# A graph-attention layer with layer norm: products one slot sooner, variance moved to ScalarE

**Trace summary.** The page is one execution under the profiler, slowest core; times in us unless marked ns, Lnnn a source line. Parts: engine busy times, 40 slices in busy tenths (PEclk is TensorE's granted clock), DMA queues, the critical chain, the costliest instruction groups (busy, mean ns, idle before and its releaser), DMA issues.

```text
span 256.7 us, 4391 instructions
## 1 busy us (share of the span) xinstructions
PE 198.7 (77%) x1140; PEld 161.3 (63%) x1140; DVE 181.3 (71%) x850; ACT 176.5 (69%) x358; POOL 133.0 (52%) x159
## 2 busy tenths in 40 slices
PE   0999994539857987996998886967677799589970
PEld 0888883438646766785687674755565577377750
DVE  5345453293388558967996895689559969979981
ACT  1367988555765959497969877777777777427682
POOL 7910001002873778388858867770785078777100
PEclk9999999795995997999799999899999889979996
DMA  6999999999999999999999999999999633334313
GB/s 268 428 443 391 416 436 420 429 440 424 419 418 403 414 416 406 411 424 403 412 408 423 417 417 413 419 418 410 420 409 417 276 131 97 100 90 114 89 63 107
DMA packets 15291, 88.94 MB, mean 346 GB/s; under 512 B 3315, under 2 KB 7555, under 8 KB 10144
## 3 DMA queue, kind: packets, MB, share of 16 engines
q1 hardware_dynamic: 9936, 75.76, 71.6%
q0 software_dynamic: 5184, 12.86, 14.0%
q10 hardware_dynamic: 144, 0.02, 0.0%
HBM read 84.26 MB, written 8.42 MB: 361 GB/s over the span
## 4 chain that ended last, share of the span: by engine, by line
DMA 50%; DVE 15%; issue 11%; PE 10%; ACT 6%; POOL 5%; SPq 1%; POOLq 0%; ACTq 0%; DVEq 0%
DMA adjb<-in_adj 40%; DMA G<-wh_rows,J 11%; PE pack_ps L481 5%; POOL G L411 5%; ACT mask L563 4%; DVE junk L820 3%; PE out_ps L458 1%; PE info_bank L445 1%; DVE info L688 1%; DVE X L860 1%; DVE R L775 1%; DVE st L864 1%; DVE Oc L851 1%; PE out_ps L460 1%; PE out_ps L456 1%
## 5 line engine op out<-in xcount | busy, mean ns | idle before, releaser
L411 POOL DMA_INDIRECT G<-wh_rows,J x96 | 104.8, 1092 | 29.6 <-issue 27.3
L563 ACT ACTIVATE mask<-adjb,neg_half 128x1536 bf16<-128x1536 int32 x64 | 97.4, 1566 | 28.2 <-DMA adjb<-in_adj 28.2
L481 PE MATMUL pack_ps<-mask,bit_w 128*128 128x256 bf16 x512 | 71.2, 300 | 30.1 <-ACT mask L563 20.8
L481 PEld LDWEIGHTS pack_ps<-mask,bit_w 128*128 128x128 bf16 x512 | 52.8, 107 | 46.6 <-ACT mask L563 27.2
L427 PE MATMUL out_ps<-WT,X 128*128 128x256 f32 x128 | 29.6, 394 | 6.3 <-DMA X<-in_turned_x 6.3
L458 PE MATMUL out_ps<-G,dg 128*128 128x257 f32 x128 | 33.6, 386 | 0.0
L688 DVE MAX8 info<-pack_ps 128x8 f32<-128x128 f32 x64 | 15.8, 288 | 24.2 <-PE pack_ps L483 24.1
L820 DVE CUSTOM_DVE_ANT_0 junk<-G,Wh 128x256 f32<-128x256 f32 x64 | 25.6, 418 | 9.3 <-DMA G<-wh_rows,J 9.2
L427 PEld LDWEIGHTS out_ps<-WT,X 128*128 128x128 f32 x128 | 24.8, 198 | 10.4 <-issue 6.3
L458 PEld LDWEIGHTS out_ps<-G,dg 128*128 128x128 f32 x128 | 24.9, 195 | 3.7
L660 DVE COPY Wh<-out_ps 128x256 f32<-128x256 f32 x32 | 13.6, 424 | 16.2 <-PE out_ps L427 16.2
(11 more groups left out here) (103 smaller groups left out, 295.2 us busy)
## 6 DMA issues: line engine op xcount, KB each, us to landing
adjb<-in_adj SPq DMA_DIRECT2D x32, 2048.0 KB, 20.4
wh_rows<-Wh POOLq DMA_DIRECT2D x4, 1032.0 KB, 13.8
X<-in_turned_x SPq DMA_DIRECT2D x4, 1024.0 KB, 8.0
out<-X SPq DMA_DIRECT2D x32, 128.0 KB
G<-wh_rows,J POOLq DMA_INDIRECT x96, 7.5
WT<-in_turned_w SPq DMA_DIRECT2D x1, 256.0 KB, 2.8
adj_d<-in_adj_own ACTq DMA_DIRECT2D x1, 16.0 KB, 3.0
```

What stands on the lines that cost most here:

```text
L411: pool.indirect_dma_start(out=G[:, g, c, :], out_offset=None, in_=wh_rows, in_offset=bass.IndirectOffsetOnAxis(ap=J[:, t, c:c + 1].bitcast ...
L481: pe.matmul(pack_ps[t % 2][:, 0:WORDS], bit_w[:, q, :], mask[:, t % 2, q * WORDS:q * WORDS + WORDS], start=q == 0, stop=False)
L563: part = act.activation(mask[:, t % 2, lo:lo + QA // 2], adjb[:, t % NA, lo:lo + QA // 2], ACT.Sign, bias=neg_half[:, 0:1])
```

**Old kernel.**

| what | value |
| --- | --- |
| time, median of 3 runs (range) | 257.73 us (256.1 to 258.56) |
| profiled execution: time, span | 258.46 us, 256.7 us |
| busy: PE, DVE, ACT, POOL | 77%, 71%, 69%, 52% |
| chain of waits: DMA of adjb, of G | 40%, 11% of the span |
| adjb loads, 2 MB each: issue to landing | 20.4 us |
| existing square on ScalarE, 128 x 256 (L552) | 409 ns |
| bytes moved, slices 2 to 30 of 40 | 391 to 443 GB/s |

**Task.**

```
Wh = x @ W.T                                     # 4096 x 256
sim = Wh @ Wh.T / (norms * norms.T + 1e-8)
alpha = softmax(where((adj > 0) | eye, sim, -inf), axis=1)
u = x + alpha @ Wh
out = (u - mean(u)) / sqrt(var(u) + 1e-5)        # over the 256 columns
```

**Change tried.** Products, dot products and every stage behind them stand one slot sooner relative to their block (gather stays at 6, product goes from 7 to 6, dot from 8 to 7, out from 15 to 14), so there is one slot less in all. VectorE no longer runs bn_stats and bn_aggr: the instruction that makes u also sums it, one small instruction for each pair of tiles turns the sums into minus the mean, and ScalarE squares u around that mean and sums the squares.

```diff
-AFTER = {"pack": 1, "find": 1, "gather": 6, "product": 7, "dot": 8, "exp": 8, "mask": 9, "spread": 10, "sum": 11,
-         "total": 11, "square": 12, "moments": 12, "var": 13, "shift": 14, "out": 15}
+AFTER = {"pack": 1, "find": 1, "gather": 6, "product": 6, "dot": 7, "exp": 7, "mask": 8, "spread": 9, "sum": 10, "total": 10, "square": 11, "centre": 11, "deviation": 11, "var": 12, "shift": 13, "out": 14}
...
+                for t in pairs(s, "deviation"):
+                    wait(act, centre_s, t // 2 + 1)
+                    for k in range(2):
+                        wait(act, dev_s, t + k - 1)
+                        act.activation(junk_a[:, k, :], X[:, t + k, :], ACT.Square, bias=centre[:, t + k:t + k + 1],
+                                       accum_out=dev[:, t + k:t + k + 1]).then_inc(dev_s, 1)
                 for t in pairs(s, "var"):
...
-            def moments(t, step):
-
-                if step == 0:
-                    wait(dve, out_done, t + 1)
-                    wait(dve, x_kept, t // 2 + 1)
-
-                    dve.scalar_tensor_tensor(out=X[:, t, :], in0=X[:, t, :], scalar=out_ps[t % 2][:, D:D + 1],
-                                             in1=out_ps[t % 2][:, 0:D], op0=ALU.mult, op1=ALU.add).then_inc(u_s, 1)
-                if step == 1:
-                    wait(dve, u_s, t + 1)
-                    dve.bn_stats(st[:, t % 2, :], X[:, t, :]).then_inc(bn_s, 1)
-                if step == 2:
-                    wait(dve, bn_s, t + 1)
-                    dve.bn_aggr(mv[:, t, :], st[:, t % 2, :]).then_inc(mv_s, 1)
+            def total(t):
+
+                wait(dve, out_done, t + 1)
+                wait(dve, x_kept, t // 2 + 1)
+
+                dve.scalar_tensor_tensor(out=X[:, t, :], in0=X[:, t, :], scalar=out_ps[t % 2][:, D:D + 1],
+                                         in1=out_ps[t % 2][:, 0:D], op0=ALU.mult, op1=ALU.add,
+                                         accum_out=usum[:, t:t + 1]).then_inc(u_s, 1)
+
+            def centred(t):
+
+                wait(dve, u_s, t + 2)
+                dve.tensor_scalar(centre[:, t:t + 2], usum[:, t:t + 2], -1.0 / D, None, ALU.mult).then_inc(centre_s, 1)
...
-                dve.tensor_tensor(ve[:, t:t + 2], mv[:, t:t + 2, 1], dsq[:, t:t + 2], ALU.add).then_inc(var_s, 1)
+                dve.scalar_tensor_tensor(out=ve[:, t:t + 2], in0=dev[:, t:t + 2], scalar=1.0 / D, in1=dsq[:, t:t + 2],
+                                         op0=ALU.mult, op1=ALU.add).then_inc(var_s, 1)
```

More of the change, by code:

```diff
@@ L170, in gnn_layer @@
         st = sb("st", [P, 2, 6])
-        mv = sb("mv", [P, T, 2])
+        usum = sb("usum", [P, T])
+        centre = sb("centre", [P, T])
+        dev = sb("dev", [P, T])
+        mv = sb("mv", [P, 2, 2])
         dsq = sb("dsq", [P, T])
@@ L223, in gnn_layer @@
         u_s = sem("u_s")
-        bn_s = sem("bn_s")
-        mv_s = sem("mv_s")
+        centre_s = sem("centre_s")
+        dev_s = sem("dev_s")
         dsq_s = sem("dsq_s")
@@ L852, in spread @@
                                   ALU.is_equal, ALU.mult).then_inc(o_set, 1)
-            def moments(t, step):
-                if step == 0:
-                    wait(dve, out_done, t + 1)
-                    wait(dve, x_kept, t // 2 + 1)
-                    dve.scalar_tensor_tensor(out=X[:, t, :], in0=X[:, t, :], scalar=out_ps[t % 2][:, D:D + 1],
-                                             in1=out_ps[t % 2][:, 0:D], op0=ALU.mult, op1=ALU.add).then_inc(u_s, 1)
-                if step == 1:
-                    wait(dve, u_s, t + 1)
-                    dve.bn_stats(st[:, t % 2, :], X[:, t, :]).then_inc(bn_s, 1)
-                if step == 2:
-                    wait(dve, bn_s, t + 1)
-                    dve.bn_aggr(mv[:, t, :], st[:, t % 2, :]).then_inc(mv_s, 1)
+            def total(t):
[7 more added lines that the diff above has]
+                dve.tensor_scalar(centre[:, t:t + 2], usum[:, t:t + 2], -1.0 / D, None, ALU.mult).then_inc(centre_s, 1)
             def variance(t):
-                wait(dve, mv_s, t + 2)
+                wait(dve, dev_s, t + 2)
                 wait(dve, dsq_s, t + 2)
-                dve.tensor_tensor(ve[:, t:t + 2], mv[:, t:t + 2, 1], dsq[:, t:t + 2], ALU.add).then_inc(var_s, 1)
+                dve.scalar_tensor_tensor(out=ve[:, t:t + 2], in0=dev[:, t:t + 2], scalar=1.0 / D, in1=dsq[:, t:t + 2],
+                                         op0=ALU.mult, op1=ALU.add).then_inc(var_s, 1)
             def shift(t):
                 wait(dve, rstd_s, t // 2 + 1)
-                dve.scalar_tensor_tensor(out=nm[:, t:t + 2], in0=mv[:, t:t + 2, 0], scalar=-1.0, in1=rstd[:, t:t + 2],
-                                         op0=ALU.mult, op1=ALU.mult).then_inc(shift_s, 1)
+                wait(dve, centre_s, t // 2 + 1)
+                dve.tensor_tensor(nm[:, t:t + 2], centre[:, t:t + 2], rstd[:, t:t + 2], ALU.mult).then_inc(shift_s, 1)
             def raised():
@@ L931, in slot @@
                 place(2)
-                for t in tiles(s, "moments"):
-                    moments(t, 1)
+                for t in pairs(s, "centre"):
+                    centred(t)
                 place(3)
@@ L953, in slot @@
                 for t in tiles(s, "total"):
-                    moments(t, 0)
+                    total(t)
                 place(9)
-                for t in tiles(s, "moments"):
-                    moments(t, 2)
                 for t in [t for t in tiles(s, "out") if t == T - 1]:
```

**Estimate beforehand.** The prediction took the stream of adjacency blocks as the bound until about 200 us, then VectorE's in-order slots and the last gathers. It summed 257.7 - 1.9 (tail) + 5.4 (stream) = 261.2 us, 8 in 10 between 253.5 and 271.

**Outcome.** The kernel now needs 9.6% more time.

The changed kernel takes 281.62 us (median of 4 runs, 280.92 to 283.88), against 257.48 us for the kernel before in the same comparison: a ratio of 1.096, with a 95% interval of 1.087 to 1.104. The profiled execution took 281.76 us with a span of 280.0 us.

The account below looks back on a forecast made before the run.

Parts of the forecast that it names:

- Slower, through products that wait for gathers in the stream: In the stream, products already waiting for gathers wait longer one slot sooner; slower by over 1% had chance 0.47.
- The wait in front of a batch's first tile grows by a slot, 5.1 us: On VectorE in the stream, a batch's first tile waits up to a slot longer for its gather, 5.1 us.
- The buffers hide two thirds of what remains, so 0.9 us a batch and 5.4 us in all: In the stream, four block buffers hide two thirds of 2.9 us, leaving 0.9 us for each of six batches, 5.4 us.
- 2.2 us of saved work on VectorE: In the stream, 0.54 us saved in each of four slots takes 2.2 us off a batch's longer wait.
- The tail 1.9 us shorter at most: After the stream, thinner VectorE slots and one slot fewer, limited by the last gather, shorten the end by 1.9 us at most.
- The first term: In the tail, the last product comes at 240.0 us against 242.23 us, a gain of 2.2 us at most.
- The second: Behind the last product, slots stay as many and two squares (0.82 us) replace the statistics (0.54 us).
- The way to the other side: In stream and tail, buffers hide stalls wholly and last lists come 2 us sooner: 254 us; faster by over 1%, chance 0.25.

**Why the prediction was right on the cause and wrong on the size.**

The main cause of the 281.6 us, against 257.5 us before: VectorE, which works in order, waits for gathered rows that GpSimd began to fetch only one slot before (a slot is one block's turn in each engine's program), and the lists of row numbers with which GpSimd fetches the next batch of four tiles are made by the same engine behind that wait. In the stream VectorE's waits for gathers grew from 9.2 us to 48.7 us. Shown by single edits: with the variance left on VectorE and only the shift made, the kernel took 284.8 us; with only the variance moved, 258.6 us; and with the whole change in place but the products taken from rows gathered two tiles earlier (which leaves out the right weights), 253.8 us instead of 281.6 us.

- **Slower, through products that wait for gathers in the stream.** Right. The prediction took it from VectorE's waits for gathers in the kernel before, 9.2 us in seven waits at two slots of distance. By the timeline these seven lie in the first half of the stream, the last at 122 us, and only three of them are a batch's first tile.
- **The wait in front of a batch's first tile grows by a slot, 5.1 us.** Too small by a quarter, and only part of it stands there: VectorE's waits grew by 6.6 us a batch, those in front of the first tile by 4.1 us, from 0.5 us to 4.6 us, and those of the tiles next to it by the rest. A slot was longer, too: the kernel before took 143.6 us for 24 slots, 6.0 us each. In one batch of the changed kernel the list stands at 146.31 us and the first products at 157.56 us: rows were ready only 11.25 us behind their list.
- **The buffers hide two thirds of what remains, so 0.9 us a batch and 5.4 us in all.** This sum is the step that failed. A batch cost 3.7 us on average and the six cost 22.4 us (165.97 us instead of 143.60 us). Term by term the prediction had 5.1 us of wait, less 2.2 us of saved work on VectorE, less 2.0 us hidden; VectorE's balance for the same stretch has 6.6 us of wait, less 0.8 us of saved work, less 2.0 us of other idle time, 3.8 us. So the wait was 1.5 us larger and the saving 1.4 us smaller than forecast. The saving was counted without the instructions that come in place of the statistics: moving the variance alone took 10.2 us off VectorE for 32 tiles, 0.32 us for a tile and not 0.54 us; and up to the same list the changed kernel does one tile more of each stage that moved. The amount absorbed was the 2.0 us forecast, but a third and not two thirds of the 5.8 us that remained, and 1.1 us of it are shorter waits for packed masks. The rest was not hidden.

  Four buffers of adjacency blocks could bridge one late batch, but here batch after batch was late, 25.8 to 29.5 us from list to list: products and lists share one engine, so the wait is in the loop from list to list, and once that loop (27.7 us on average) is longer than the blocks need (23.9 us a batch in the kernel before), the blocks wait. ScalarE's wait for blocks, 20.2 us before, fell to 0.6 us, and the DMA engines' share in the stretch fell from 1.00 to 0.91.
- **The tail 1.9 us shorter at most.** It is 0.6 us longer. The first term held: from the last four-tile list to the last products 2.0 us were won, 2.2 us forecast. The second was mis-sized: behind the last products 2.5 us were lost, 0.3 us forecast. A square with its accumulator read takes 0.50 + 0.19 us, not 0.41 us, and the sums of the next to last tile, for which the prediction had no term, took 3.4 us instead of 2.0 us at a granted clock of 0.59 (part of it at the lower level, 1.2 GHz), after TensorE had idled 2.72 us.
- **The way to the other side, 254 us if the stalls were hidden and the last lists came 2 us sooner.** The stalls were not hidden. With the products on older rows the kernel took 253.8 us, but that the two numbers agree is luck: there the last four-tile list came 0.75 us later than in the kernel before and the last gather started 1.1 us later, and the gain was in the tail, 45.3 us instead of 51.2 us, where the products waited for no fresh rows.

Of the rival causes, GpSimd's queue order is a small part at most. In the changed kernel the instruction that builds Oc, the matrix for a tile's third gathered row, has moved ahead of another tile's gathers, and it waits for that tile's exponential. With the gathers ahead of Oc again the kernel took 280.7 us, and the intervals of the two ratios to the kernel before, 1.075 to 1.092 and, for the changed kernel, 1.087 to 1.104, overlap. The same order put into the kernel before cost 9 us by itself: its first four batches took 110.9 us, where the kernel before took 93.1 us and the changed kernel 112.8 us. So order and distance do not add up, and the distance is enough without the order (280.7 us). The order in turn cost nothing that shows where the products did not wait for fresh rows: the kernel of 253.8 us has it as the changed kernel does.

In the Trainium skill, "DMA: Bandwidth & Descriptors", section "Anatomy of one DMA — SWDGE (gpsimd) path", fits a transfer issued from GpSimd by 2.0 us plus its bytes over 436 GB/s; for the 132 KB of one gather that is an estimate of 2.3 us, and the shortest landing in the changed kernel was 2.7 us. That is the shortest one only: beside the stream of blocks a gather took a median of 7.5 us to land in the kernel before and 5.4 us in the changed one, whose blocks leave holes. The section "Queues, rings and completion order" of the same page of the Trainium skill says that each DMA engine goes round the queues that have work for it; these landings fit that, but no run here shows the turns themselves. A distance in slots has to be set by the landing under load, not by the shortest one.

**What to carry to other kernels.**

Before a consumer is moved nearer to an indirect load, look for waits on that load that are already in the trace: where there are some, there may be no distance to give. Here there were seven, 9.2 us in all, and the lost slot (6.0 us) came on top in full, 6.6 us a batch. Ask then whether the waiting engine also makes what starts the next load; if so, the wait is in a loop and is paid in every turn; here it cost 3.7 us a batch in spite of four buffers of blocks. Work taken off VectorE won nothing while the blocks set the pace (258.6 us with the variance alone moved). What VectorE had to spend on the longer waits was that work and its other idle time, here 0.8 and 2.0 us a batch.

**What was not expected of the hardware.**

A square on ScalarE that sums its output is two instructions in the trace of the changed kernel, 498 ns for the square with a bias and 190 ns for reading the accumulator, and the two squares of the last pair of tiles took 1.09 us in the chain that ended last; the statistics on VectorE that they replaced stood in that chain of the kernel before with 0.35 and 0.19 us for a tile. And TensorE ran the same eight passes of the next to last tile's sums in 2.0 us at a granted clock of 1.00 in the kernel before and in 3.4 us at 0.59 in the changed one, after a pause of 2.72 us in which VectorE made the last tile's products, which had waited for their gather, and ScalarE the weights.
